# A graph network's new state, transposed and bounced through DRAM in two halves of its features

### What is the reference?

```python
def reference(x, adj, w3, b3, u3, bu3, w4, b4, w5, b5, u5, bu5):
    h = x                                        # (16, 512, 256)
    for _ in range(3):
        a = einsum('nm,bmd->bnd', adj, h)        # aggregation over nodes
        av = concatenate([a, a], axis=-1)        # in and out matrix are both adj
        z = sigmoid(lin(av, w3, b3) + lin(h, u3, bu3))
        r = sigmoid(lin(av, w4, b4) + lin(h, u3, bu3))
        hv = tanh(lin(av, w5, b5) + lin(r * h, u5, bu5))
        h = (1 - z) * h + z * hv
    return layernorm(x + h)
```

### What was edited?

The transpose of the new state is made in two halves, one per half `k` of the features. The first stands between VectorE's last multiplication and last addition of the second half; the second follows that addition. Each half has a DRAM buffer, a store and a semaphore of its own, and each is read back by four reads of 64 KB in place of 128 KB. The waits of ScalarE and VectorE are recounted for it, and the wait for `hn_moved` stands ahead of the first half.

```diff
-        h_blocks = v[:, :, :].rearrange("p k n -> p (k n)").rearrange("p (j f) -> p j f", j=Q)
+        HF = QF // K
+        def h_blocks(k):
+            return v[:, k, :].rearrange("p (j f) -> p j f", j=Q)
...
-        bounce = nc.dram_tensor("bounce", (P, C * D), F32, kind="Internal").ap()
-        bounce_blocks = bounce.rearrange("(q e) (j f) -> j e q f", q=Q, j=Q)
+        bounce = [nc.dram_tensor(f"bounce{k}", (P, N), F32, kind="Internal").ap() for k in range(K)]
+        bounce_blocks = [b.rearrange("(q e) (j f) -> j e q f", q=Q, j=Q) for b in bounce]
...
-                sp.wait_ge(blocks_ready, u)
-                sp.dma_start(bounce, h_blocks[:, :, :].rearrange("p j f -> p (j f)")).then_inc(blocks_stored, 16)
-                sp.wait_ge(blocks_stored, 16 * u)
-                if residuals is not None:
-                    sp.wait_ge(y_ready, residuals)
-                for j in range(Q):
-                    sp.dma_start(landing[E * j:E * (j + 1), :, :], bounce_blocks[j]).then_inc(hn_sent, 16)
+                for k in range(K):
+                    sp.wait_ge(blocks_ready, K * (u - 1) + k + 1)
+                    sp.dma_start(bounce[k], v[:, k, :]).then_inc(blocks_stored[k], 16)
+                for k in range(K):
+                    sp.wait_ge(blocks_stored[k], 16 * u)
+                    if k == 0 and residuals is not None:
+                        sp.wait_ge(y_ready, residuals)
+                    for j in range(Q):
+                        sp.dma_start(landing[E * j:E * (j + 1), :, k * HF:(k + 1) * HF], bounce_blocks[k][j]
+                                     ).then_inc(hn_sent, 16)
...
-                act.wait_ge(hn_sent, 16 * Q * u)
+                act.wait_ge(hn_sent, 16 * K * Q * u)
...
                 times_z(u, 1)
+                transpose_blocks(u, parity, 0, ended_before)
                 plus_state(u, 1, h, parity)
...
-            def transpose_blocks(u, parity, ended_before=False):
-                if ended_before:
+            def transpose_blocks(u, parity, k, ended_before=False):
+                if k == 0 and ended_before:
                     hn_moved(u - 1)
-                dve.wait_ge(h_ready, 2 * u)
-                nc.vector.transpose(h_blocks[:, :, :].rearrange("p j (f e) -> p j f e", e=E),
-                                    ht[:, parity, :, :].rearrange("p k n -> p (k n)")
-                                    .rearrange("p (f j i) -> p j f i", j=Q, i=E)).then_inc(blocks_ready, 1)
+                dve.wait_ge(h_ready, 2 * u - 1 + k)
+                nc.vector.transpose(h_blocks(k).rearrange("p j (f e) -> p j f e", e=E),
+                                    ht[:, parity, k, :].rearrange("p (f j i) -> p j f i", j=Q, i=E)
+                                    ).then_inc(blocks_ready, 1)
...
-                    transpose_blocks(u, other, ended_before=k_unit < 2)
+                    transpose_blocks(u, other, 1)
                     square_sum(u, 1, 1, pair_sum, 5, 2)
```

More of the change, by code:

```diff
@@ L186, in gated_graph_resnorm @@
         hn_sent = sem("hn_sent")
-        blocks_stored = sem("blocks_stored")
+        blocks_stored = [sem(f"blocks{k}_stored") for k in range(K)]
         y_ready = sem("y_ready")
@@ L613, in candidate @@
                 if not (isinstance(u, int) and u == 1):
-                    act.wait_ge(blocks_stored, 16 * (u - 1))
+                    for k in range(K):
+                        act.wait_ge(blocks_stored[k], 16 * (u - 1))
                 for o in range(K):
@@ L773, in _ @@
                 unit(PAIRS - 1, k_unit, last_pair=True)
-            act.wait_ge(blocks_stored, 16 * LAST)
+            for k in range(K):
+                act.wait_ge(blocks_stored[k], 16 * LAST)
             for half in range(HALVES):
@@ L911, in hn_moved @@
             def hn_moved(u):
-                dve.wait_ge(hn_sent, 16 * Q * u)
+                dve.wait_ge(hn_sent, 16 * K * Q * u)
             def adjacency_rest(c):
@@ L952, in plus_state, with new_state @@
                 nc.vector.tensor_tensor(ht[:, parity, o, :], v[:, o, :], h[:, o, :], ALU.add).then_inc(h_ready, 1)
-            def new_state(u, h, parity, whole=None):
+            def new_state(u, h, parity, whole=None, ended_before=False):
                 less_state(u, 0, h)
@@ L1111, in unit @@
                     source = moved_rows if 1 < k_unit else rows(i, parity)
-                    new_state(u, h_before, other, source if split_last else None)
+                    new_state(u, h_before, other, source if split_last else None, split_last and k_unit < 2)
                 if very_first:
@@ L1118, in unit @@
                 elif isinstance(u, int) and u < PLAIN:
+                    transpose_blocks(u, other, 1)
                     split_x_t(0, 1)
-                    transpose_blocks(u, other)
                     aggregation_rest(u, 0)
```

### What did one profiled run look like?

The page is one execution under the profiler, slowest core; times in us unless marked ns, Lnnn a source line. Parts: engine busy times, 40 slices in busy tenths (PEclk is TensorE's granted clock), DMA queues, the critical chain, the costliest instruction groups (busy, mean ns, idle before and its releaser), DMA issues.

```text
span 921.4 us, 15119 instructions
## 1 busy us (share of the span) xinstructions
PE 910.3 (99%) x4901; PEld 783.8 (85%) x4901; DVE 789.0 (86%) x1547; ACT 526.5 (57%) x996; POOL 27.4 (3%) x42
## 2 busy tenths in 40 slices
PE   8999999999999999999999999999999999999996
PEld 6888888888888888888888888888888888888885
DVE  7988789887898878988889888898888888888887
ACT  5555565555655565555655565556655565556554
POOL 0000000000000000000000000000000000000001
PEclk9999999999999999999999999999999999999999
DMA  6221212222123221232113412133122421221213
GB/s 228 92 92 65 73 46 92 92 94 91 46 91 108 96 68 46 91 121 84 68 46 114 134 49 68 51 127 118 46 68 69 138 89 46 91 69 46 70 46 115
DMA packets 44410, 77.95 MB, mean 85 GB/s; under 512 B 4832, under 2 KB 28896, under 8 KB 44384
## 3 DMA queue, kind: packets, MB, share of 16 engines
q1 hardware_dynamic: 44384, 77.62, 25.2%
HBM read 44.57 MB, written 33.03 MB: 84 GB/s over the span
## 4 chain that ended last, share of the span: by engine, by line
PE 80%; DVE 10%; DMA 6%; issue 2%; ACT 1%; SPq 1%; DVEq 0%; POOL 0%; POOLq 0%
PE ps_r L471 12%; PE ps_r L387 8%; PE ps_r L388 8%; PE ps_r L389 8%; PE ps_v L387 8%; PE ps_v L388 7%; PE ps_v L389 7%; PE ps_agg L426 6%; PE ps_agg L432 6%; PE ps_agg L428 6%; DMA hn<-bounce 3%; DMA bounce<-v 3%; DVE hn_rest L802 1%; DVE rh L1015 1%; DVE v L941 1%
## 5 line engine op out<-in xcount | busy, mean ns | idle before, releaser
L387 PE MATMUL ps_r<-a_head,w_head 128*128 128x512 f32 x384 | 149.4, 389 | 0.0
L389 PE MATMUL ps_r<-a_head,w_rest 128*128 128x512 f32 x384 | 149.4, 389 | 0.0
L388 PE MATMUL ps_r<-a_rest,w_head 128*128 128x512 f32 x384 | 149.4, 389 | 0.0
L426 PE MATMUL ps_agg<-adj_head,hn_head 128*128 128x256 f32 x552 | 147.5, 289 | 0.0
L428 PE MATMUL ps_agg<-adj_rest,hn_head 128*128 128x256 f32 x552 | 143.2, 281 | 0.0
L682 ACT ACTIVATE z<-ps_r,bias 128x512 f32<-128x512 f32 x96 | 66.2, 690 | 118.0 <-PE ps_r L389 118.0
L426 PEld LDWEIGHTS ps_agg<-adj_head,hn_head 128*128 128x128 f32 x552 | 103.9, 188 | 11.9 <-issue 3.0
L432 PE MATMUL ps_agg<-adj_head,hn_rest 128*128 128x256 f32 x552 | 110.8, 282 | 0.0
L428 PEld LDWEIGHTS ps_agg<-adj_rest,hn_head 128*128 128x128 f32 x552 | 104.7, 190 | 3.7
L631 ACT COPY rh<-ps_agg 128x256 f32<-128x256 f32 x138 | 51.5, 374 | 71.5 <-PE ps_agg L432 70.3
L736 ACT ACTIVATE r<-ps_r,bias 128x512 f32<-128x512 f32 x96 | 66.2, 690 | 38.8 <-PE ps_r L389 38.8
(11 more groups left out here) (132 smaller groups left out, 1903.4 us busy)
## 6 DMA issues: line engine op xcount, KB each, us to landing
bounce<-v SPq DMA_DIRECT2D x47, 512.0 KB, 2.6
hn<-bounce SPq DMA_DIRECT2D x128, 128.0 KB, 2.9
x_all<-in_x SPq DMA_DIRECT2D x16, 512.0 KB, 4.0
xt<-in_x_t SPq DMA_DIRECT2D x16, 512.0 KB, 4.9
hn_ended<-bounce SPq DMA_DIRECT2D x60, 128.0 KB, 2.9
out<-x_all SPq DMA_DIRECT2D x15, 512.0 KB, 3.4
x_all<-in_w_t SPq DMA_DIRECT2D x3, 512.0 KB, 8.0
x_all<-in_adj_t SPq DMA_DIRECT2D x4, 256.0 KB, 5.4
```

The source lines that it names most:

```text
L387: nc.tensor.matmul(acc, lhs_head, rhs_head, start=first, stop=False, skip_group_check=joins)
L388: nc.tensor.matmul(acc, lhs_head, rhs_rest, start=False, stop=False, skip_group_check=joins)
L389: return nc.tensor.matmul(acc, lhs_rest, rhs_head, start=False, stop=last, skip_group_check=joins)
L426: nc.tensor.matmul(acc, hn_head[:, h, c, :], adj_head[:, a, c, :], start=c == 0 and not joins, stop=False, skip_group_check=joins)
```

### What were the times without the change?

| what | value |
|---|---|
| time, median of 3 | 923.88 us (923.03 to 924.03) |
| the profiled execution | 923.16 us, span 921.4 us |
| TensorE matmuls (PE) | 910.3 us busy, 99% |
| VectorE (DVE) | 789.0 us, 86% |
| ScalarE (ACT) | 526.5 us, 57% |
| mean granted TensorE clock | 0.998 |
| transpose, 128x1024 | 47 times, mean 1245 ns |
| elementwise, 128x512 and 128x256 | about 0.69 and 0.42 us |
| store `bounce<-v`, issue to landing | 47 times 512 KB, 2.6 us |
| read `hn<-bounce`, issue to landing | 128 times 128 KB, 2.9 us |

### What was predicted before the run?

The prediction took the kernel to be bound by TensorE, busy 910.3 of 921.4 us. A chain 0.03 us earlier, worth nothing to TensorE, and a landing within 0.3 us of before gave 923.9 us, no change, range 922.7 to 927.0.

### Did it help?

About level: a run takes 0.35% less time than it did.

The change made the kernel faster: 920.52 us (median of 7, 919.88 to 921.06) against 923.88 us of the kernel before run beside it. The ratio is 0.9965, 95% interval 0.9954 to 0.9975. The profiled execution's span fell from 921.4 to 918.0 us.

A forecast was written before the change was run, and what follows sets the result against it.

The forecast's parts named there:

- a unit takes 18.75 us whatever its kind: On TensorE, for every unit: it is busy nearly throughout, so the change can save almost nothing there, only get in its way.
- The slack of the read-back: Before the second reset product, held by ScalarE: VectorE idled 0.24 us, so about that much delay of the rows is free.
- The waits of TensorE's matmuls: TensorE's waits over the whole span: about 5 us in all, the repeated one among them 0.6 us.
- landing within 0.3 us of before: Read-back: first store 1.4 us earlier, eight issues take 3.5 us instead of 1.74, last read issued about when it was.
- A half transpose: On VectorE: a half costs about 0.71 us, the two together 0.17 us more than the single transpose of 1.25 us.
- the way from the last multiplication to the first sum of squares: VectorE's chain of 2.61 us, no slack: 0.17 us added, about 0.2 us back by overlap, 0.03 us earlier, worth nothing to TensorE.
- The strongest way named to be wrong: First chain on VectorE about 0.1 us longer, TensorE stalls 0.07 us in each of 46 units: 3.2 us, 927.1 us.

### Why was the prediction wrong?

The forecast was 923.9 us, no change, 922.7 to 927.0. The kernel took 920.52 us, 0.35% less.

**The main cause.** In the kernel before, the rows that a unit reads back from DRAM landed too late in eight of its 48 units, and each of these units lost 0.1 to 0.9 us. VectorE sums the rows ahead of the second product of reset gate and state, so late rows delay that product, and TensorE's weight loads wait for it. The change lets the rows land about 1.2 us earlier, and those eight units together take 4.00 us less. That the landing is the cause, and not VectorE's new order, two runs show: with that order kept, but the reads held back until both halves were stored, the kernel took 929.1 us; with both half transposes behind the last addition, so that the rows came 0.7 us later, 923.8 us. Everything else is small: the other units between the first and the last give 0.27 us, and the first unit, whose order on VectorE the change also altered, loses 0.64 us.

**The step that failed: that a unit takes 18.75 us whatever its kind, so that almost nothing can be saved.** This was read from a stretch in the middle of the loop, where it holds. In pair 0, in the first turn of the loop and in pair 7 units took up to 19.58 us. The slack of the read-back, 0.24 us on VectorE in one quiet unit, was then taken for that of all; in the eight units the rows came 0.3 to 1.0 us later than in the quiet ones (3.12 to 3.89 us from the unit's first `z` activation instead of 2.85), which is past what they can bear; another unit bore 3.24 us without loss. The forecast asked only whether the change would make the rows later, and never whether they were late already.

**A view that misled.** The waits of TensorE's matmuls showed 0.6 us for the operand that comes late, 5 us in all, most of it at start-up. The stall stood on the weight loads, which go ahead of the matmuls: 3.5 us for the same operand and 1.7 us more behind it, and no line of either in the kernel after. But 3.0 us of idle weight loads elsewhere also went and cost nothing, so such a line counts only where the unit takes longer.

**A term that was mis-sized: landing within 0.3 us of before.** The rows came 2.85 - 1.67 = 1.18 us earlier in the quiet units. The first reads did start 2 us earlier (1.4 us from the earlier store, 0.6 us from its landing in 2.0 us instead of 2.6), and the last was issued about when it had been; but a read of 64 KB takes 2.0 us from issue to landing where one of 128 KB took 2.9, and the forecast had left that unchanged. With the eight smaller reads alone, started no earlier than before, the rows stand at 3.7 us and the kernel takes 949.4 us, 2.75% more than before; with split stores but reads that wait for both, 929.1 us. So the smaller reads need the early start; an early start with reads of the old size was not run.

**What held.** A half transpose takes 0.70 us (0.71 was forecast), and the way from the last multiplication to the first sum of squares shortened from 2.61 to 2.55 us (2.58 was forecast). It was thought worth nothing; from the candidate's activation to the next unit's first gate all kernels run with half transposes and the loop left whole take 0.8 to 0.9 us less over the run (485.6 against 486.5 us), also the one whose halves both stand behind the last addition. So that small gain does not hang on the place of the first half; 0.5 us of it lies in the eight late units and is in the 4.00 us. Whether the halves or the split stores give it was not tried. The strongest way named to be wrong, a half transpose that does not overlap, did not happen.

**Why the eight units were late.** They lie where code is executed for the first time, and in each of the eight an instruction packet falls into the time of the store and the reads: on queue q8 in six, on q14 in two. The profile of the kernel before has 15 packets with 0.25 MB on q8, about 17 KB each; those on q14 are smaller (11 with 0.09 MB). The delay shows in more than one place. In units 2 and 45 the store landed some 0.9 us late; in units 3, 9, 10 and 46 the last read did, in unit 10 with its last bytes trickling in at 4 to 21 GB/s for some 1.2 us. In the first unit that reads rows back, some 0.3 us of the delay is VectorE's, which there split the next input ahead of the transpose. The Trainium skill, "Runtime: NRT & Kernel Launch", Instruction fetch mechanics, says that an engine's sequencer fetches its code in blocks of 16 KiB by a DMA queue of its own; the size of the packets on q8 agrees. It calls the cost of a block mostly hidden; here new code cost up to 4 us, by way of a transfer that TensorE waits for. That new code is the cause was shown by moving it: with the loop written as two, the middle of the run got new code and its packets, and three units that had been quiet lost 1.19 us in the kernel before and nothing in the kernel after (the kernels took 928.6 and 923.9 us, of which 4.0 and 3.7 us were lost at the turns of the new loop). That the packets themselves hold up the transfers is argued from their falling together in time, not shown. In one of the three units the rows were late because SyncE needed 2.58 us to issue its four reads instead of 1.74, with a packet on q8 in that time; whether the packet held SyncE up, or new code of its own, stays open, and so does which of the 16 DMA engines held the late bytes.

**What the change left.** The first unit's 0.64 us comes from the split of the next input, which the change moved behind the transposes: with it back in front of the second half the kernel took 918.94 us, 0.44% less than before (interval 0.30% to 0.57%), and that unit 18.97 us.

### What carries over to other kernels?

A loop's quiet turns do not stand for the whole run: before calling a kernel bound by one engine, compare every stage with the best of its kind, the first turn and the unrolled ends above all, and look at the waits of the weight loads and of the matmuls, since either view can hide what the other shows. A transfer whose slack is a few tenths of a us needs a reserve for the moments when code is loaded; here starting its first half early bought that, while smaller reads alone made the kernel 2.75% slower. When a change reorders an engine's program for one case, look at the other branches that it touched.

### What did the runs show of the hardware that was not expected?

- Where instruction packets fell (one of about 17 KB on q8, a smaller one on q14, or both), stores of 256 KB took up to 4.0 us from issue to landing instead of 2.1, and the rows read back came up to 2.1 us late, where data traffic of the same amount in the loop's later turns delayed neither. In one such unit SyncE's issue of four reads took 2.58 us instead of 1.74.
- Cutting a read from 128 KB (runs of 1 KB) to 64 KB (runs of 512 bytes) shortened it from 2.9 to 2.0 us from issue to landing, while SyncE's issue of one stayed at 0.43 to 0.46 us (1.74 us for four, 3.67 us for eight).
- With two loops of three turns instead of one of six, the second loop lost 1.8 to 2.0 us at each of its two turns, in both kernels: VectorE stood still behind the turn for 1.9 us, with the activation that it needed long done, and TensorE then waited for VectorE's sum; the single loop loses nothing that is seen (18.75 us). The Trainium skill, "Runtime: NRT & Kernel Launch", Instruction fetch mechanics, says that a taken branch to code that is not at hand stalls until it is fetched; a q14 packet of 0.01 MB does lie at the start of VectorE's stop in units 29 and 35 of both. That it carries VectorE's code was not shown. Why the first loop and the single loop are spared was not tried.
